# A conv on a scaled residual: tap products from the unscaled residual, scaled in the copy and added up by transposes

## The chip, the cores and the metric

The kernel runs on the 8 NeuronCores of one Trainium2 chip, one batch element per core; the cores don't exchange data. The metric is the device time of the slowest core in microseconds (us), as the median of several executions. The engines are called TensorE (PE in the profile; its weight loads are PEld), VectorE (DVE), ScalarE (ACT), GpSimd (POOL) and SyncE (SP, which here only issues DMAs).

## What is computed

Two gated layers of a Flamingo block on 128 tokens of width 128, all in float32. The part that matters here is the start of the first feed-forward part, whose input is the layer norm of the residual `x` after the first cross attention:

```python
x = x + tanh(g_xattn[0]) * xattn0(ctx, ctx, layernorm(x), mask, W_merge, b_merge)
x = x + tanh(g_ffn[0]) * ffn0(layernorm(x), ...)
...
def ffn0(x, ...):                               # x: the normalised residual, 128 tokens x 128
    xc = depthwise_causal_conv(x.T, dw_kernel) + dw_bias     # K = 3 taps, pad 2 on the left
    xc = silu(pw_w @ xc + pw_b)
    x1 = x + xc.T
    logits = x1 @ router_w.T + router_b                      # 8 experts, the top 2 are kept
    rw = softmax of the top two, else 0
    ye = silu(x1 @ expert_w.T + expert_b)                    # 8 experts, all computed
    moe_out = (sum over e of rw[e] * ye[e]) @ out_w.T + out_b
    h = rmsnorm(x1 + moe_out) * norm_w
    return h + gelu(h @ down.T + down_b) @ up.T + up_b
x = x + tanh(g_xattn[1]) * xattn1(layernorm(x), ctx, ...)
x = x + tanh(g_ffn[1]) * ffn1(layernorm(x), ...)             # 64 routed experts and a shared one
```

## The kernel before

Everything is one block of 128 x 128, so there are no loops over tokens: the program is a chain of small products, written by hand in a fixed order for each engine, with a named semaphore for each hand-over. `wait(engine, "name")` holds the engine, and all that is written behind it on that engine, until the instruction with `signal(..., "name")` has ended. `product(dst, a, b)` is a float32 matmul, with `a` loaded as the weights and `b` moving; the profile shows it as two weight loads and two passes. `keep_warm(bank, n)` is n bf16 products of constants whose result nobody reads.

The steps around the change, in the order of the chain:

1. TensorE makes the residual after the first attention twice, in two PSUM banks: as tokens x width (`x1_ps`) and turned, width x tokens (`x1T_ps`). The mean is already out of it; the scale `rstd` of the layer norm is not in it yet.
2. ScalarE squares and sums `x1_ps` (`square_sum`, L381), GpSimd raises that to the power -1/2 (`power`, L309): `ln1_rstd`. VectorE meanwhile copies `x1T_ps` to `x1_T` (L486).
3. `rstd` holds one number per token, one on each partition, but `x1_T` has the tokens along the free side. So TensorE turns it into a row that is the same on all partitions (`rstd_row_ps`, a product with `ident`), and VectorE multiplies: `u_T = x1_T * rstd_row_ps` (L490). `u_T` has two zero columns ahead, the conv's padding.
4. The depthwise conv and the pointwise product `pw_w` are one: for each tap k, `pwk[k]` is `pw_T` scaled by that tap (ScalarE, L389, three times), and three products add up in `pw_ps`, each from `u_T` moved by a column.
5. ScalarE makes `s_T = silu(pw_ps + conv_bias)` (L392), VectorE `y_T = s_T + u_T` (L502), TensorE the router's logits (`logits0_ps`, from `u_T` and from `s_T`) and the 8 experts (`ez_ps`, four chunks of 256 columns in banks 0 to 3, from `y_T` and `expT`). Each chunk's bias is put there ahead of it by a product with one row (`ones_pp`, `eb`), four such products together: called the bias group below.
6. VectorE finds the top two (L506 to L514, with a tanh on ScalarE, L394), ScalarE takes the silu of each chunk (L397), VectorE weights it (`es_w`, L519), TensorE adds up the eight turned blocks by transposing products (`is_transpose=True`, L680) into `comb_ps`.
7. Then come the rmsnorm, the gelu part, and `x2`, the residual for the second layer (`x2_ps`, `x2T_ps`). Some of its summands are put there early: `x2_ps` gets `xb` and `ctx_in` times `G` right behind the conv's products.

VectorE also has, between `u_T` and `y_T` in its order, four instructions that prepare the weights `g_ffu` (L493 to L498), which are not needed before step 7. In the profile's names of tiles the numbers are left out, so `x_T` stands for `x1_T` (and for `x2_T`), and all PSUM tiles are `bank`. L610 is the line of `product`, L623 that of `keep_warm`, L616 that of `turn`.

Of the kernel before, what the change touches and what calls it, by code (L numbers as in the profile page):

```python
# [9 lines left out]
ALU = mybir.AluOpType  # L10
ACT = mybir.ActivationFunctionType
AX_X = mybir.AxisListType.X

P = 128
# [30 lines left out]
def flamingo_core(nc, gated_in, head_in, mask, xattn0_in, conv_in, expert_T, expert_b, ffn0_in, ff_up, xattn1_in, up_w, down_w, out):  # L45

    D = P
    LK = mask.shape[1]
    E0 = expert_T.shape[1] // D
    HID = ff_up.shape[0] - 1  # L50
    KD = 3
# [17 lines left out]
    EPS_AT, MEAN_AT, DX = D, D + 1, D + 2  # L69
# [12 lines left out]
    with ExitStack() as ctx:  # L82
        def sb(name, shape, dt=F32):
            return ctx.enter_context(nc.sbuf_tensor(name, shape, dt))
# [15 lines left out]
        def part(tile, pack, name):  # L100
            return tile[:, PACKED[pack][0][name]]
# [4 lines left out]
        ctx_in = xattn0[0:LK, PACKED["xattn0"][0]["ctx"]]  # L106
        pw_T, dwk, dwb, pwb, r0_T, r0b = (part(conv, "conv", n) for n in ("pw_T", "dwk", "dwb", "pwb", "r0_T", "r0b"))
# [6 lines left out]
        ident = sb("ident", [P, P])  # L114
# [15 lines left out]
        pwk = sb("pwk", [P, KD, D])  # L130
# [10 lines left out]
        rstd = sb("rstd", [P, 5])  # L141
# [8 lines left out]
        G = sb("G", [LK, DX])  # L150
        xc = sb("xc", [P, D])
        xb = sb("xb", [P, DX])
# [7 lines left out]
        neg_bqK = sb("neg_bqK", [P, LK])  # L160

        x1_T = sb("x1_T", [P, P])
        u_T = sb("u_T", [P, KD - 1 + P])
        s_T = sb("s_T", [P, P])
        y_T = sb("y_T", [P, P])
        yb_T = sb("yb_T", [P, P])
# [8 lines left out]
        es_w = sb("es_w", [P, E0, D])  # L175
# [38 lines left out]
        bank = [ctx.enter_context(nc.psum_tensor(f"bank{n}", [P, 512], F32)) for n in range(8)]  # L214

        ksum_ps, scores_ps = bank[2][:, 0:LK], bank[3][:, 0:LK]
        ez_ps = [bank[n][:, 0:CW] for n in range(CHUNKS)]
        G_ps, rstd_row_ps, pw_ps, comb_ps = bank[4][0:LK, 0:DX], bank[4][:, 0:P], bank[4][:, 0:P], bank[4][:, 0:P]
        x1_ps, x1T_ps = bank[5][:, 0:DX], bank[6][:, 0:P]
        x2_ps, x2T_ps = x1_ps, x1T_ps  # L220
        logits0_ps, bias_ps, out_ffd_ps = bank[7][:, 0:E0], bank[3][:, 3 * P:3 * P + 1], bank[2][:, 0:HID + 1]
# [8 lines left out]
        def sem(name):  # L230
            return ctx.enter_context(nc.semaphore(name))
# [3 lines left out]
        conv_loaded, ffn0_loaded, xattn1_loaded = sem("conv_loaded"), sem("ffn0_loaded"), sem("xattn1_loaded")  # L235
# [8 lines left out]
        down_done = sem("down_done")  # L244

        once = {name: sem(name) for name in (
            "first_const ones_ready gl_ones_ready ident_ready consts_ready eps_ready uT_pad mask_ready gates_ready merge_scaled merge_gated merge_b_ready "
            "merge_b_mean_ready neg_mean_ready x_centred xb_ready xb_mean_ready pwk_ready ffd_ready g_norm_ready ffu_mean g_ffu_ready "
            "ksum_done scores_done scores_read ln0_stats ln0_mean ln0_var ln0_rstd shifted_ready att_exp att_ready KT_done V_done KT_copied V_mean "
            "V_centred G_done G_copied x1_done WK_done WK_copied bqK_copied bias_ready conv_bias_ready "  # L250
            "ln1_ssq ln1_rstd x1T_done x1T_copied rstd_row_done uT_ready pw_done silu_ready y_ready yb_ready logits0_done "
            "mid_ready tanh_ready rw_ready ez_done es_ready weighted comb_done "
# [16 lines left out]
        def wait(eng, name):  # L269
            eng.wait_ge(once[name], 1)  # L270

        def signal(instruction, name):
            return instruction.then_inc(once[name], 1)
# [22 lines left out]
        def _(pool):  # L296
            g = nc.gpsimd
# [19 lines left out]
            g.memset(rms_eps_root[:], float(RMS_EPS * D) ** 0.5).then_inc(once["consts_ready"], 1)  # L317
            for pad in (lv, top0, gv, gtop):
                g.memset(pad[:], PAD).then_inc(once["consts_ready"], 1)
            g.memset(u_T[:, 0:KD - 1], 0.0).then_inc(once["uT_pad"], 1)  # L320
            g.memset(xb[:, EPS_AT:MEAN_AT], float(LN_EPS * D) ** 0.5).then_inc(once["eps_ready"], 1)
            for tile in (gated_merge, gh, g_ffu, V_c):
                g.memset(tile[:, EPS_AT:MEAN_AT], 0.0).then_inc(once["eps_ready"], 1)
# [31 lines left out]
        def _(act):  # L355
            a = nc.scalar
# [28 lines left out]
            act.wait_ge(conv_loaded, 16)  # L385
            wait(act, "bias_ready")
            signal(a.activation(conv_bias[:], bias_ps, ACT.Identity, bias=pwb), "conv_bias_ready")
            for k in range(KD):
                a.activation(pwk[:, k, :], pw_T, ACT.Copy, scale=dwk[:, k:k + 1]).then_inc(once["pwk_ready"], 1)  # L389
            wait(act, "pw_done")  # L390
            wait(act, "conv_bias_ready")
            signal(a.activation(s_T[:], pw_ps, ACT.Silu, bias=conv_bias[:]), "silu_ready")  # L392
# [40 lines left out]
        def _(dve):  # L433
            v = nc.vector
# [47 lines left out]
            wait(dve, "G_done")  # L482
            signal(v.tensor_copy(G[:], G_ps), "G_copied")

            wait(dve, "x1T_done")
            signal(v.tensor_copy(x1_T[:], x1T_ps), "x1T_copied")  # L486
            wait(dve, "rstd_row_done")
            wait(dve, "x1T_copied")
            wait(dve, "uT_pad")
            signal(v.tensor_tensor(u_T[:, KD - 1:], x1_T[:], rstd_row_ps, ALU.mult), "uT_ready")  # L490

            dve.wait_ge(ffu_loaded, 16)
            link(v.bn_stats(ffu_bn[:], ffu[:]))  # L493
# [5 lines left out]

            wait(dve, "silu_ready")  # L500
            wait(dve, "uT_ready")
            signal(v.tensor_tensor(y_T[:], s_T[:], u_T[:, KD - 1:], ALU.add), "y_ready")  # L502

            wait(dve, "logits0_done")
            dve.wait_ge(once["consts_ready"], 5)
# [100 lines left out]
        def _(pe):  # L606
            mm = nc.tensor.matmul

            def product(dst, a_, b_, name=None, start=True, stop=True):
                last = mm(dst, a_, b_, start=start, stop=stop)  # L610
                if name:
                    signal(last, name)
                return last

            def turn(dst, src, name):
                signal(nc.tensor.transpose(dst, src, ident[:]), name)  # L616

            bf16_ones = nc.const_aps.tensor(1.0, (P, 2 * P), BF16)

            def keep_warm(spare, n):  # L620

                for _ in range(n):
                    mm(bank[spare][:, 0:2 * P], bf16_ones[:, 0:P], bf16_ones, start=True, stop=True)  # L623
# [25 lines left out]
            pe.wait_ge(conv_loaded, 16)  # L649
            product(bias_ps, pw_T, dwb, "bias_ready")  # L650
            product(logits0_ps, ones_pp[0:1, :], r0b[0:1, :], stop=False)
            keep_warm(4, 4)

            wait(pe, "ln1_rstd")
            product(rstd_row_ps, rstd[:, 1:2].broadcast_to([P, P]), ident[:], "rstd_row_done")
            pe.wait_ge(eb_loaded, 16)
            wait(pe, "scores_read")
            wait(pe, "conv_bias_ready")
            for n in range(CHUNKS):
                row = slice(n * P // CHUNKS, n * P // CHUNKS + 1)  # L660
                product(ez_ps[n], ones_pp[row, :], eb[row, :], stop=False)
            pe.wait_ge(once["pwk_ready"], 3)
            wait(pe, "uT_ready")
            for k in range(KD):
                product(pw_ps, pwk[:, k, :], u_T[:, k:k + P], "pw_done" if k == KD - 1 else None, start=k == 0, stop=k == KD - 1)
            product(logits0_ps, u_T[:, KD - 1:], r0_T, start=False, stop=False)
            product(x2_ps, ident[:], xb[:], stop=False)
            product(x2_ps, ctx_in, G[:], start=False, stop=False)

            wait(pe, "silu_ready")  # L670
            product(logits0_ps, s_T[:], r0_T, "logits0_done", start=False)
            pe.wait_ge(exp_loaded, 16)
# [4 lines left out]
            for e in range(E0):  # L677
                if e % PAIR == 0:
                    pe.wait_ge(once["weighted"], e // PAIR + 1)
                last = mm(comb_ps, es_w[:, e, :], ident[:], start=e == 0, stop=e == E0 - 1, is_transpose=True)  # L680
            signal(last, "comb_done")

            pe.wait_ge(once["ffd_ready"], 2)
# [10 lines left out]
            product(KT_ps, wk, ctx_T, "KT_done")  # L694
            product(V_ps, ctx_T, wv, "V_done")
            product(x2T_ps, ident[:], x1_T[:], stop=False)
            keep_warm(2, 2)
            wait(pe, "KT_copied")
            product(WK_ps, wq_T, KT[:])
            product(bqK_ps, bq.broadcast_to([P, P]), KT[:], "WK_done")  # L700
# [130 lines left out]
```

## Time and profile before

| | |
|---|---|
| time, median of 3 (lowest, highest) | 44.88 us (44.86, 44.92) |
| the profiled execution | 44.91 us |
| span of its slowest core (7), first to last instruction | 43.1 us |
| spans of cores 0 to 7 | 42.3, 42.5, 42.4, 42.2, 42.9, 42.0, 42.4, 43.1 us |
| busy on core 7: PE, PEld, DVE, ACT, POOL | 91%, 79%, 53%, 55%, 23% of the span |
| chain that ended last, by engine | PE 75%, DVE 9%, ACT 7%, issue 2%, POOL 1% |

The profile shows one execution, on its slowest core. All times in the rows are microseconds from the first instruction of that core. A matmul's end is modelled, so products that stream one behind the other overlap in the records, and a busy PE is not a PE at its peak; the distance between the starts of two passes tells more. 1.8 us of the 44.91 lie outside the span. The column of the granted TensorE clock stands at 1.00 for all of core 7's span.

### The profile page before, as it was taken

The numbers are of one execution on the slowest core, as the hardware profiler recorded it, in microseconds if no ns is written. First come the engines' busy times: TensorE is split into PE (matmuls) and PEld (weight loads), VectorE is DVE, ScalarE is ACT, GpSimd is POOL, SyncE is SP. The second block draws the span as 40 slices with busy tenths as digits, with TensorE's granted clock in tenths as the row PEclk, the third lists the DMA queues.
The fourth block names the chain that finished last, engine by engine and source line by source line (L and its number), as shares of the span: only waits on it lengthen the run. The fifth ranks groups of instructions, "written<-read, shape, count | busy, mean of one in ns | idle before, by whom it ended". The sixth has DMA issues, their size and how long they took to land.

```text
span 43.1 us, 842 instructions; the slowest of 8 cores (42.0 to 43.1 us)
## 1 busy us (share of the span) xinstructions
PE 39.2 (91%) x282; PEld 34.1 (79%) x282; DVE 23.0 (53%) x87; ACT 23.6 (55%) x59; POOL 10.1 (23%) x35
## 2 busy tenths in 40 slices
PE   2999999999999999999997899999999999999700
PEld 2758867999598858978566699979999999999500
DVE  2105486202637795365286249988999997000110
ACT  0490949427330999514999749699659791000000
POOL 3605530008700000130500074809180000000000
PEclk9999999999999999999999999999999999999999
DMA  0288798999999999999974100000000000000001
GB/s 0 41 251 110 111 204 250 288 265 299 261 276 313 342 338 332 332 339 370 291 323 201 65 0 8 0 0 0 15 0 0 0 0 0 0 0 0 0 8 53
DMA packets 1928, 6.13 MB, mean 142 GB/s; under 512 B 351, under 2 KB 1156, under 8 KB 1796
## 3 DMA queue, kind: packets, MB, share of 16 engines
q1 hardware_dynamic: 1636, 5.94, 47.3%
q10 hardware_dynamic: 288, 0.14, 1.1%
q8 instruction: 2, 0.03, 0.3%
q14 instruction: 2, 0.02, 0.1%
HBM read 6.02 MB, written 0.07 MB: 141 GB/s over the span
## 4 chain that ended last, share of the span: by engine, by line
PE 75%; DVE 9%; ACT 7%; issue 2%; POOL 1%; DVEq 0%
PE bank L610 31%; PE bank L748 17%; PE bank L623 15%; PE bank L741 8%; PE bank L680 3%; ACT L362 3%; DVE allowed L575 2%; ACT squares L381 2%; DVE gbest L570 2%; POOL rstd L309 1%; PE bank L616 1%; DVE x2c_total L556 1%; ACT att L416 1%; DVE x_out L603 1%; ACT sg L422 1%
## 5 line engine op out<-in xcount | busy, mean ns | idle before, releaser
L623 PE MATMUL bank<-const-bfloat16-1.0 128*128 128x256 bf16 x43 | 8.6, 357 | 0.8 <-PEq L823 0.8
L741 PE MATMUL bank<-x3c_T,up_sb 128*128 128x128 f32 x68 | 8.3, 276 | 0.0
L741 PEld LDWEIGHTS bank<-x3c_T,up_sb 128*128 128x128 f32 x68 | 7.9, 192 | 0.0
L748 PE MATMUL bank<-down_sb,hid 128*128 128x128 f32 x64 | 7.5, 275 | 0.0
L362 ACT ACT_TABLE_LOAD x5 | 6.4, 1283 | 1.7 <-PEq L823 1.6
L748 PEld LDWEIGHTS bank<-down_sb,hid 128*128 128x128 f32 x64 | 7.3, 192 | 0.0
L623 PEld LDWEIGHTS bank<-const-bfloat16-1.0 128*128 128x128 bf16 x43 | 5.1, 127 | 2.2 <-issue 0.7
L309 POOL TENSOR_TENSOR rstd<-ssq,neg_half 128x1 f32<-128x1 f32 x4 | 2.2, 560 | 15.7 <-ACT squares L381 15.7
L427 ACT ACTIVATE relu<-bank 128x512 f32<-128x512 f32 (+1 forms) x9 | 5.1, 568 | 1.5 <-PE bank L741 1.3
L595 DVE TENSOR_TENSOR hid<-sq,c_T 128x512 f32<-128x512 f32 x8 | 5.7, 759 | 0.2
L352 POOL TENSOR_TENSOR sq<-relu 128x512 f32<-128x512 f32 x3 | 3.1, 1040 | 2.6 <-ACT relu L427 2.6
L430 ACT ACTIVATE sq<-relu 128x512 f32<-128x512 f32 (+1 forms) x6 | 3.6, 596 | 0.2
L603 DVE SCALAR_TENSOR_TENSOR x_out<-bank,esum,x3s 128x128 f32<-128x128 f32 x1 | 0.4, 351 | 4.3 <-PE bank L748 4.3
L381 ACT ACTIVATE squares<-bank 128x129 f32<-128x129 f32 x4 | 1.1, 278 | 2.4 <-PE bank L610 2.4
L610 PE MATMUL bank<-expT,y_T 128*128 128x256 f32 x8 | 2.0, 388 | 0.0
L519 DVE TENSOR_TENSOR es_w<-es,rw 128x256 f32<-128x256 f32 x4 | 1.6, 426 | 0.1
L610 PEld LDWEIGHTS bank<-expT,y_T 128*128 128x128 f32 x8 | 1.4, 189 | 0.2
L397 ACT ACTIVATE es<-bank 128x256 f32<-128x256 f32 x4 | 1.5, 378 | 0.1
L680 PE MATMUL bank<-ident,es_w 128*128 128x128 f32 x8 | 1.5, 294 | 0.0
L454 DVE BATCH_NORM_STATS2 bn<-head 128x6 f32<-128x128 f32 x1 | 0.3, 294 | 2.1 <-DMA head<-head_in 2.1
L680 PEld LDWEIGHTS bank<-ident,es_w 128*128 128x128 f32 x8 | 0.8, 141 | 0.7 <-DVE es_w L519 0.5
L392 ACT ACTIVATE s_T<-bank,conv_bias 128x128 f32<-128x128 f32 x1 | 0.4, 367 | 1.4 <-PE bank L610 1.4
(191 smaller groups left out, 62.7 us busy)
## 6 DMA issues: line engine op xcount, KB each, us to landing
down_sb<-down_w SPq DMA_DIRECT2D x1, 2176.0 KB, 18.8
up_sb<-up_w SPq DMA_DIRECT2D x2, 768.0 KB, 12.0
up_sb<-up_w SPq DMA_DIRECT2D x1, 640.0 KB, 8.8
expT<-expert_T SPq DMA_DIRECT2D x1, 512.0 KB, 5.8
xattn<-xattn_in SPq DMA_DIRECT2D x1, 321.0 KB, 6.8
ffn<-ffn_in SPq DMA_DIRECT2D x1, 225.0 KB, 4.9
head<-head_in SPq DMA_DIRECT2D x1, 166.5 KB, 2.6
xattn<-xattn_in ACTq DMA_DIRECT2D x1, 128.0 KB, 3.4
```

Of the source, the lines that this page charges most:

```text
L309: signal(g.tensor_tensor(rstd[:, n:n + 1], var, neg_half[:], ALU.pow), rstd_name)
L352: g.tensor_tensor(sq[:, cols], relu[:, cols], relu[:, cols], ALU.mult).then_inc(squared_pool, 1)
L362: a.activation(unused[:, n:n + 1], neg_half[:], function)
L381: signal(a.activation(squares[:, n, :], src, ACT.Square, scale=scale, accum_out=ssq[:, n:n + 1]), name)
L427: a.activation(relu[:, cols], z_bank[n % Z_BANKS][:, 0:cols.stop - cols.start], ACT.Relu).then_inc(relu_done, 1)
L430: a.activation(sq[:, cols], relu[:, cols], ACT.Square).then_inc(squared_act, 1)
L595: v.tensor_tensor(hid[:, (n - 1) * GW:n * GW].rearrange("p (j t) -> p j t", t=P), sq[:, group_slice(n)].rearrange("p (j t) -> p j t", t=P) ...
L610: last = mm(dst, a_, b_, start=start, stop=stop)
L623: mm(bank[spare][:, 0:2 * P], bf16_ones[:, 0:P], bf16_ones, start=True, stop=True)
L680: last = mm(comb_ps, es_w[:, e, :], ident[:], start=e == 0, stop=e == E0 - 1, is_transpose=True)
L741: last = mm(dst, up_sb[:, at:at + P], x3c_T[:], start=True, stop=True)
L748: last = mm(routed_ps, hid[:, at:at + P], down_sb[:, SH + at:SH + at + P], start=n == 1 and j == 0, stop=n == GROUPS and j == JB - 1)
```

## The change

The three tap products no longer wait for the scale of the layer norm. They are made from the unscaled, turned residual `x1_T`, now loaded as the weights, with `pwk[k]` moving, so each comes out as tokens x width, one in each of three PSUM banks (`taps_ps`). There the scale is one number per partition: the copy to SBUF (`conv_taps`) multiplies by it, on ScalarE for taps 2 and 0, on VectorE for tap 1. Three transposing products then turn the copies and add them up in `pw_ps`, each into columns moved by its delay. `u_T` is still made for `y_T` and the router, and no longer has the two zero columns. `pwk` is scaled on VectorE, ahead of the copy of `x1T_ps`, and no longer on ScalarE. `rstd_row_ps` is a transposing product in a bank of its own. Four `keep_warm` products ahead of the scale's wait go; the bias group now stands behind the conv; the two early summands of `x2_ps` move to where two `keep_warm` products stood ahead of `KT_copied`.

```diff
-        u_T = sb("u_T", [P, KD - 1 + P])
+        conv_taps = sb("conv_taps", [P, KD, D])
+        u_T = sb("u_T", [P, P])
...
-        G_ps, rstd_row_ps, pw_ps, comb_ps = bank[4][0:LK, 0:DX], bank[4][:, 0:P], bank[4][:, 0:P], bank[4][:, 0:P]
+        G_ps, rstd_row_ps, pw_ps, comb_ps = bank[4][0:LK, 0:DX], bank[5][:, 2 * P:3 * P], bank[4][:, 0:P], bank[4][:, 0:P]
+        taps_ps = bank[2][:, P:2 * P], bank[6][:, P:2 * P], bank[4][:, P:2 * P]
...
             signal(a.activation(conv_bias[:], bias_ps, ACT.Identity, bias=pwb), "conv_bias_ready")
-            for k in range(KD):
-                a.activation(pwk[:, k, :], pw_T, ACT.Copy, scale=dwk[:, k:k + 1]).then_inc(once["pwk_ready"], 1)
+            wait(act, "ln1_rstd")
+            for k in (2, 0):
+                wait(act, f"tap{k}_done")
+                a.activation(conv_taps[:, k, :], taps_ps[k], ACT.Copy, scale=rstd[:, 1:2]).then_inc(once["tap_by_act"], 1)
...
             signal(v.tensor_copy(G[:], G_ps), "G_copied")
 
+            dve.wait_ge(conv_loaded, 16)
+            for k in range(KD):
+                v.tensor_scalar(pwk[:, k, :], pw_T, dwk[:, k:k + 1], None, ALU.mult).then_inc(once["pwk_ready"], 1)
             wait(dve, "x1T_done")
             signal(v.tensor_copy(x1_T[:], x1T_ps), "x1T_copied")
+            wait(dve, "ln1_rstd")
+            wait(dve, "tap1_done")
+            signal(v.tensor_scalar(conv_taps[:, 1, :], taps_ps[1], rstd[:, 1:2], None, ALU.mult), "tap_by_dve")
             wait(dve, "rstd_row_done")
             wait(dve, "x1T_copied")
-            wait(dve, "uT_pad")
-            signal(v.tensor_tensor(u_T[:, KD - 1:], x1_T[:], rstd_row_ps, ALU.mult), "uT_ready")
+            signal(v.tensor_tensor(u_T[:], x1_T[:], rstd_row_ps, ALU.mult), "uT_ready")
...
+            def turned(dst, src, start=True, stop=True):
+
+                rows = src.shape[0]
+                return mm(dst, src, ident[0:rows, 0:rows], start=start, stop=stop, is_transpose=True)
+
+            def tap(k, **group):
+                late = KD - 1 - k
+                return turned(pw_ps[:, late:], conv_taps[0:P - late, k, :], **group)
...
             product(logits0_ps, ones_pp[0:1, :], r0b[0:1, :], stop=False)
-            keep_warm(4, 4)
-
+
+            pe.wait_ge(once["pwk_ready"], 3)
+            wait(pe, "x1T_copied")
+            for k in (2, 1, 0):
+                product(taps_ps[k], x1_T[:], pwk[:, k, :]).then_inc(once[f"tap{k}_done"], 1)
             wait(pe, "ln1_rstd")
-            product(rstd_row_ps, rstd[:, 1:2].broadcast_to([P, P]), ident[:], "rstd_row_done")
+            signal(turned(rstd_row_ps, rstd[:, 1:2].broadcast_to([P, P])), "rstd_row_done")
+            pe.wait_ge(once["tap_by_act"], 1)
+            tap(2, stop=False)
+            wait(pe, "tap_by_dve")
+            tap(1, start=False, stop=False)
+            pe.wait_ge(once["tap_by_act"], 2)
+            signal(tap(0, start=False), "pw_done")
+
             pe.wait_ge(eb_loaded, 16)
...
                 product(ez_ps[n], ones_pp[row, :], eb[row, :], stop=False)
-            pe.wait_ge(once["pwk_ready"], 3)
             wait(pe, "uT_ready")
-            for k in range(KD):
-                product(pw_ps, pwk[:, k, :], u_T[:, k:k + P], "pw_done" if k == KD - 1 else None, start=k == 0, stop=k == KD - 1)
-            product(logits0_ps, u_T[:, KD - 1:], r0_T, start=False, stop=False)
-            product(x2_ps, ident[:], xb[:], stop=False)
-            product(x2_ps, ctx_in, G[:], start=False, stop=False)
-
+            product(logits0_ps, u_T[:], r0_T, start=False, stop=False)
             wait(pe, "silu_ready")
...
             product(x2T_ps, ident[:], x1_T[:], stop=False)
-            keep_warm(2, 2)
+            product(x2_ps, ident[:], xb[:], stop=False)
+            product(x2_ps, ctx_in, G[:], start=False, stop=False)
             wait(pe, "KT_copied")
```

TensorE's order between the router's bias and the first expert transpose, before the change (the names are out<-in; in brackets the semaphores that a row waits for):

```order
L623 MATMUL bank<-const-bfloat16-1.0 128x256 x4
L610 MATMUL bank<-ident,rstd 128x128 [waits ln1_rstd]
L610 MATMUL bank<-eb,ones_pp 128x256 [waits conv_bias_ready,scores_read,eb_loaded]
L610 MATMUL bank<-eb,ones_pp 128x256 x3
L610 MATMUL bank<-u_T,pwk 128x128 [waits uT_ready,pwk_ready]
L610 MATMUL bank<-u_T,pwk 128x128 x2
L610 MATMUL bank<-conv,u_T 128x8
L610 MATMUL bank<-xb,ident 128x130
L610 MATMUL bank<-G,xattn 128x130
L610 MATMUL bank<-conv,s_T 128x8 [waits silu_ready]
L610 MATMUL bank<-expT,y_T 128x256 [waits y_ready,exp_loaded]
```

The same place after the change, where `product` is L618, `turned` L629 and `keep_warm` L640:

```order
L618 MATMUL bank<-pwk,x_T 128x128 [waits x1T_copied,pwk_ready]
L618 MATMUL bank<-pwk,x_T 128x128 x2
L629 MATMUL bank<-ident,rstd 128x128 [waits ln1_rstd]
L629 MATMUL bank<-ident,conv_taps 128x128 [waits tap_by_act]
L629 MATMUL bank<-ident,conv_taps 128x127 [waits tap_by_dve]
L629 MATMUL bank<-ident,conv_taps 128x126 [waits tap_by_act]
L618 MATMUL bank<-eb,ones_pp 128x256 [waits conv_bias_ready,scores_read,eb_loaded]
L618 MATMUL bank<-eb,ones_pp 128x256 x3
L618 MATMUL bank<-conv,u_T 128x8 [waits uT_ready]
L618 MATMUL bank<-conv,s_T 128x8 [waits silu_ready]
L618 MATMUL bank<-expT,y_T 128x256 [waits y_ready,exp_loaded]
```

The three conv products stand ahead of the scale's wait instead of behind it, four transposing products with waits of their own follow, and the bias group has moved behind them.

VectorE's order from the copy of `G` to `y_T`, before the change:

```order
L483 COPY G<-bank 77x130 [waits G_done]
L486 COPY x_T<-bank 128x128 [waits x1T_done]
L490 TENSOR_TENSOR u_T<-x_T,bank 128x128 [waits uT_pad,x1T_copied,rstd_row_done]
L493 BN_STATS ffu_bn<-ffu 33x6 [waits ffu_loaded]
L494 BN_AGGR ffu_mv<-ffu_bn 33x2 [waits dve_chain]
L497 TENSOR_SCALAR g_ffu<-ffu,ffu_mv,tg 33x128 [waits gates_ready,ffu_mean]
L498 TENSOR_SCALAR g_ffu<-ffu_mv,tg 33x1
L502 TENSOR_TENSOR y_T<-s_T,u_T 128x128 [waits uT_ready,silu_ready]
```

And after it:

```order
L486 COPY G<-bank 77x130 [waits G_done]
L490 TENSOR_SCALAR pwk<-conv 128x128 [waits conv_loaded]
L490 TENSOR_SCALAR pwk<-conv 128x128 x2
L492 COPY x_T<-bank 128x128 [waits x1T_done]
L495 TENSOR_SCALAR conv_taps<-bank,rstd 128x128 [waits tap1_done,ln1_rstd]
L498 TENSOR_TENSOR u_T<-x_T,bank 128x128 [waits x1T_copied,rstd_row_done]
L501 BN_STATS ffu_bn<-ffu 33x6 [waits ffu_loaded]
L502 BN_AGGR ffu_mv<-ffu_bn 33x2 [waits dve_chain]
L505 TENSOR_SCALAR g_ffu<-ffu,ffu_mv,tg 33x128 [waits gates_ready,ffu_mean]
L506 TENSOR_SCALAR g_ffu<-ffu_mv,tg 33x1
L510 TENSOR_TENSOR y_T<-s_T,u_T 128x128 [waits uT_ready,silu_ready]
```

Four instructions are new there, three ahead of the copy of `x_T` and one between it and `u_T`; the four on `ffu` still stand between `u_T` and `y_T`.

TensorE's order at the start of step 7's second half, before the change (`KT` is the second attention's key, `x_T<-...` an early summand):

```order
L610 MATMUL bank<-head,xattn 128x77 [waits xattn1_loaded]
L610 MATMUL bank<-xattn,head 77x128
L610 MATMUL bank<-x_T,ident 128x128
L623 MATMUL bank<-const-bfloat16-1.0 128x256 x2
L610 MATMUL bank<-KT,xattn 128x77 [waits KT_copied]
L610 MATMUL bank<-KT,xattn 128x77
```

And after it:

```order
L618 MATMUL bank<-head,xattn 128x77 [waits xattn1_loaded]
L618 MATMUL bank<-xattn,head 77x128
L618 MATMUL bank<-x_T,ident 128x128
L618 MATMUL bank<-xb,ident 128x130
L618 MATMUL bank<-G,xattn 128x130
L618 MATMUL bank<-KT,xattn 128x77 [waits KT_copied]
L618 MATMUL bank<-KT,xattn 128x77
```

Two float32 products of 130 columns stand where two bf16 products of 256 did, behind the same row and ahead of the same wait.

## Rows read from the trace of the kernel before

**Rows 1.** The chain that ended last: start us, us, what

```profile
10.81 2.58 PE bank L610 x24
```

**Rows 2.** The timeline from 9 us: start us, us, engine line op out<-in

```profile
9.18 0.63 PE L610 MATMUL bank<-xattn,G 77*128 77x128 f32 x2
...
9.41 0.28 ACT L381 ACTIVATE squares<-bank 128x129 f32<-128x129 f32 x1 [1.37 <-PE bank L610]
...
9.84 0.29 DVE L486 COPY x_T<-bank 128x128 f32<-128x128 f32 x1 [1.43 <-PE bank L610]
9.86 0.58 POOL L309 TENSOR_TENSOR rstd<-ssq,neg_half 128x1 f32<-128x1 f32 x1 [3.65 <-ACT squares L381]
...
10.19 0.34 PEld L623 LDWEIGHTS bank<-const-bfloat16-1.0 128*128 128x128 bf16 x4
...
10.65 0.39 PE L610 MATMUL bank<-ident,rstd 128*128 128x128 f32 x2
```

**Rows 3.** The timeline from the bias group to the experts

```profile
10.96 0.31 PEld L610 LDWEIGHTS bank<-eb,ones_pp 1*128 1x128 f32 x8
...
11.07 0.29 DVE L490 TENSOR_TENSOR u_T<-x_T,bank 128x128 f32<-128x128 f32 x1 [0.94 <-PE bank L610]
...
11.61 0.74 PEld L610 LDWEIGHTS bank<-u_T,pwk 128*128 128x128 f32 x6 [0.33 <-issue]
11.61 0.94 PE L610 MATMUL bank<-u_T,pwk 128*128 128x128 f32 x6
...
12.06 0.20 DVE L498 TENSOR_SCALAR g_ffu<-ffu_mv,tg 33x1 f32<-33x1 f32 x1
...
12.58 0.37 ACT L392 ACTIVATE s_T<-bank,conv_bias 128x128 f32<-128x128 f32 x1 [1.40 <-PE bank L610]
...
12.98 0.29 DVE L502 TENSOR_TENSOR y_T<-s_T,u_T 128x128 f32<-128x128 f32 x1 [0.72 <-ACT s_T L392]
13.00 0.30 PEld L610 LDWEIGHTS bank<-conv,s_T 128*128 128x128 f32 x2
13.05 0.34 PE L610 MATMUL bank<-conv,s_T 128*128 128x8 f32 x2
13.39 1.59 PEld L610 LDWEIGHTS bank<-expT,y_T 128*128 128x128 f32 x8
```

**Rows 4.** The timeline: the pwk scaling on ScalarE

```profile
10.21 0.98 ACT L389 ACTIVATE pwk<-conv 128x128 f32<-128x128 f32 x3
```

**Rows 5.** The timeline: the issue of the DMA of conv, VectorE copy of G

```profile
1.63 0.43 SPq L282 DMA_DIRECT2D conv<-conv_in  x1
...
8.12 0.29 DVE L483 COPY G<-bank 77x130 f32<-77x130 f32 x1 [0.84 <-PE bank L610]
```

**Rows 6.** DMA issues: tile, queue, KB, us to landing

```profile
conv<-conv_in SPq DMA_DIRECT2D x1, 74.5 KB, 3.7
```

**Rows 7.** Groups of instructions: transposing products, xcount | busy us, mean ns | idle

```profile
L680 PE MATMUL bank<-ident,es_w 128*128 128x128 f32 x8 | 1.5, 294 | 0.0
```

**Rows 8.** The timeline: from the logits to the weighted experts

```profile
13.95 0.30 ACT L394 ACTIVATE th<-lv,mid 128x8 f32<-128x8 f32 x1 [1.00 <-DVE mid L509]
...
14.15 1.65 ACT L397 ACTIVATE es<-bank 128x256 f32<-128x256 f32 x4
14.37 0.17 DVE L514 SCALAR_TENSOR_TENSOR rw<-th,half 128x8 f32<-128x8 f32 x1
14.62 1.64 DVE L519 TENSOR_TENSOR es_w<-es,rw 128x256 f32<-128x256 f32 x4
```

**Rows 9.** The timeline around the second attention key

```profile
18.29 0.21 PEld L623 LDWEIGHTS bank<-const-bfloat16-1.0 128*128 128x128 bf16 x2
...
18.59 0.52 PEld L610 LDWEIGHTS bank<-KT,xattn 128*128 128x128 f32 x4
...
19.41 0.27 ACT L407 ACTIVATE gl_T<-bank 32x128 f32<-32x128 f32 x1 [0.87 <-PE bank L616]
...
19.95 0.29 PEld L610 LDWEIGHTS bank<-g_ffu,gl_T 33*128 33x128 f32 x2
```

More of the change, by code:

```diff
@@ L246, in flamingo_core @@
         once = {name: sem(name) for name in (
-            "first_const ones_ready gl_ones_ready ident_ready consts_ready eps_ready uT_pad mask_ready gates_ready merge_scaled merge_gated merge_b_ready "
+            "first_const ones_ready gl_ones_ready ident_ready consts_ready eps_ready mask_ready gates_ready merge_scaled merge_gated merge_b_ready "
             "merge_b_mean_ready neg_mean_ready x_centred xb_ready xb_mean_ready pwk_ready ffd_ready g_norm_ready ffu_mean g_ffu_ready "
-            "ksum_done scores_done scores_read ln0_stats ln0_mean ln0_var ln0_rstd shifted_ready att_exp att_ready KT_done V_done KT_copied V_mean "
+            "tap0_done tap1_done tap2_done tap_by_act tap_by_dve ksum_done scores_done scores_read ln0_stats ln0_mean ln0_var ln0_rstd shifted_ready att_exp att_ready KT_done V_done KT_copied V_mean "
             "V_centred G_done G_copied x1_done WK_done WK_copied bqK_copied bias_ready conv_bias_ready "
@@ L319, in _ @@
                 g.memset(pad[:], PAD).then_inc(once["consts_ready"], 1)
-            g.memset(u_T[:, 0:KD - 1], 0.0).then_inc(once["uT_pad"], 1)
             g.memset(xb[:, EPS_AT:MEAN_AT], float(LN_EPS * D) ** 0.5).then_inc(once["eps_ready"], 1)
@@ L501, in _ @@
             wait(dve, "uT_ready")
-            signal(v.tensor_tensor(y_T[:], s_T[:], u_T[:, KD - 1:], ALU.add), "y_ready")
+            signal(v.tensor_tensor(y_T[:], s_T[:], u_T[:], ALU.add), "y_ready")
             wait(dve, "logits0_done")
@@ L679, in _ @@
                     pe.wait_ge(once["weighted"], e // PAIR + 1)
-                last = mm(comb_ps, es_w[:, e, :], ident[:], start=e == 0, stop=e == E0 - 1, is_transpose=True)
+                last = turned(comb_ps, es_w[:, e, :], start=e == 0, stop=e == E0 - 1)
             signal(last, "comb_done")
```

## The prediction

> **What bounds the kernel now.** I read the chain that ended last first. From 10.81 to 13.39 us it is one piece of 24 TensorE records [rows 1], which covers the place of the change; but "PE" there only means that the records touch each other. The timeline of the same stretch says what the end waits for.
>
> The residual's pass that `square_sum` needs ends at about 9.4. ScalarE sums from 9.41, GpSimd's power runs 9.86 to 10.44, TensorE turns the scale in 10.65 to 11.04, VectorE makes `u_T` in 11.07 to 11.36 [rows 2, 3]. The conv's products could follow, but they begin at 11.61: the bias group was let in ahead of them at 10.96, and its weight loads and passes hold TensorE for 0.65 us [rows 3]. The conv takes 0.94, to 12.55; silu 12.58 to 12.95; `y_T` 12.98 to 13.27; the experts' first weight load is at 13.39 [rows 3]. So one thread leads from the scale to the experts, each link waiting for the one before, with TensorE's bias group as one link of it. Behind it everything is a chain again (silu of the chunks, weighting, rmsnorm, second attention, routing), so I take it that what the first experts' load gains goes through to the end, unless a step below eats it. All is read on core 7, which ended last.
>
> One more thing is to be read there. Two passes of 128 columns take 0.63 us at 9.18, with 0.42 for each record, and 0.39 at 10.65, with 0.27 for each: 0.21 against 0.11 from start to start [rows 2]. So the clock rose from 1.2 to 2.4 GHz at about 9.5 on this core, although the column of the granted clock says 1.00 all along. The change lies wholly behind that place.
>
> **The change, step by step.** Times are those of core 7; a hand-over costs 0.04 (12.55 to 12.58 to ScalarE, 11.04 to 11.07 to VectorE) or 0.05 to 0.12 to TensorE (silu's end 12.95 to the load at 13.00, `y_T`'s end 13.27 to the load at 13.39) [rows 3].
>
> *`pwk` on VectorE.* Three products of 128 columns from and to SBUF. The trace has none like it at that place; from below I take 0.2 each, from above ScalarE's 0.39 (three in 0.98) [rows 4]; nearest are VectorE's own 0.29 on the same shape [rows 3]. VectorE is free from 8.41 [rows 5], when the copy of `G` ends, to 9.84, when it copies `x_T` [rows 2]: 1.43 us for 0.87, at most 1.18. Its input was issued at 1.63 [rows 5] and lands 3.7 later [rows 6], at 5.3. It costs nothing. Were the cover gone, the copy of `x_T` would be late, and with it all three tap products.
>
> *The tap products.* They want the copy (ends 10.13) and TensorE behind the router's bias, where the warm-up's first load stood at 10.19 [rows 2]. So they start at 10.20. The conv's six passes say how they run: one load each 0.11 (six in 0.74, each 0.19), a first product complete after 0.94 less four times 0.11, or 0.50 [rows 3]. Taps 2, 1, 0 are there at 10.70, 10.92, 11.14. The scale is there at 10.44, so it is no longer what they wait for.
>
> *The row of the scale.* One transposing pass streams behind them; it ends 0.11 behind tap 0's last, at 11.25. In between VectorE copies tap 1, 10.95 to 11.24 (0.29 as all its copies from PSUM here). `u_T` starts at 11.28 instead of 11.07: **0.21 late**.
>
> *The copies on ScalarE.* Scaled copies of 128 columns from PSUM aren't in the trace. The square of the same shape is 0.28 [rows 2], the scaled one from SBUF 0.39 [rows 4]. I take 0.30, as the source is PSUM. Tap 2: 10.74 to 11.04. Tap 0 is the late one: 11.18 to 11.48, at most 11.57.
>
> *The transposes.* Taps 2 and 1 are turned while tap 0 is copied. Tap 0's load goes at 11.53. A transposing product's record is 0.29 in the mean of eight [rows 7]; this one starts on an idle array, so I take 0.33. The conv is complete at 11.86 instead of 12.55, 0.69 earlier; with the dear copy 11.95. Silu: 11.90 to 12.27.
>
> *`y_T`.* Silu is no longer its last input. VectorE must first do the four instructions on `ffu`, which end 1.19 behind `u_T`'s start (12.26 less 11.07) [rows 3]. With `u_T` at 11.28 they end at 12.47, and `y_T` starts at 12.50 instead of 12.98: **0.48 earlier**, not 0.68. They were hidden in the wait for silu; now they are what is late.
>
> *TensorE up to the experts.* The bias group is now behind the last tap. Before, it began 0.08 ahead of the modelled end of the product before it (10.96 against 11.04) [rows 2, 3]; so 11.78, and 0.65 more is 12.43. The two router products take four loads at 0.11: 12.87. `y_T` is ready at 12.79 and its load, at the same 0.12, goes at 12.91. So TensorE and VectorE arrive within 0.05 of each other, and the experts start at 12.91 instead of 13.39: 0.48 earlier. Two links agree, so a mistake of 0.05 in either doesn't carry far. That the early summands of `x2_ps` are gone from the silu's wait gains nothing before, since they filled an idle time.
>
> *The router.* Its second product loads at 12.65 instead of 13.00 and gives the logits 0.35 earlier, not 0.48. The top two then end at 14.19 (14.54 less 0.35) [rows 8]. The silu of chunk 0 stands behind the tanh on ScalarE and comes 0.35 earlier too; the first weighting starts at 14.27 instead of 14.62. Of the four chunks the later ones come every 0.43, and VectorE needs 0.41 for each (1.64 for four) [rows 8], so most of these 0.13 are caught up. I book 0.03.
>
> *The summands at the second key.* Two bf16 products, two loads in 0.21, make room for four loads at 0.11. `KT`'s product started its loads at 18.59, 0.30 behind the first warm-up load [rows 9]; four loads are 0.44, so it is 0.14 late. The gelu that hangs on the pass behind it runs 19.41 to 19.68, and what needs it loads at 19.95 [rows 9]: 0.27, of which 0.05 is the hand-over. The 0.14 are covered; without that cover all 0.14 would count. I book 0.02.
>
> **Sum:** 0.48 less 0.03 less 0.02 is 0.43. The profiled execution, 44.91 with a span of 43.1, becomes 44.48; it stood 0.03 above the median, so I forecast **44.45**.
>
> **A rule that speaks against it.** Four warm-up products go, and four of the passes at this place are now transposing ones. The trace has eight transposing products in step 6, with a mean record of 0.29 [rows 7]: that is near the 0.27 of the fast passes and far from the 0.42 of the slow ones [rows 2]. The keys' loads behind them, at 18.59, still go four in 0.52, 0.11 apart [rows 9]. By this the sum stands. The Trainium skill (TensorE: Matmul & The Clock Gate, Part 4: PE-mode transpose) says that transposes don't count as work for the clock in the way of other products, and don't bring the high clock themselves; by that rule the stretch would run at the low one, which is rival C below. The trace agrees only as far as these eight go: they neither ran slow nor brought it down.
>
> **The rivals.**
>
> *A. The hand-overs eat it.* The new path has two more crossings between engines, and TensorE serves three waits in turn. If each ScalarE copy takes 0.39, the hand-overs to TensorE 0.12 instead of 0.05, and the bias group begins only when the last transpose is complete, the group ends at 12.67 (12.02 and 0.65), and the experts start at 13.11; with 0.14 lost at the key the gain is 0.14: 44.74. For it: the 0.12 ahead of the experts. Against: most hand-overs are short. Chance 16%, for anything from 0.1 to 0.25.
>
> *B. More than forecast.* VectorE's block on `ffu` is quicker than before, and the bias group begins right behind the issue of the last transpose, near 11.55, instead of at its end. Then silu sets `y_T`: 12.30 instead of 12.98, 0.68 earlier, or 44.20. For it: a group of other rows of the array needn't wait for the one before it to drain. Against: it did wait at 10.96, and both must be quicker at once. Chance 8%, for over 0.55.
>
> *C. Slower: the clock falls.* If TensorE went back to 0.21 a pass behind the taps, the experts' eight passes alone, whose loads go 1.59 in all [rows 3] or 0.20 to 0.22 each, would need twice that, 1.6 more: 44.45 and 1.6 is 46.1. It decides from about a quarter of that stretch on, two slow expert passes making up for the 0.43. For it: the warm-up products gone, and a wait of about 0.2 for tap 0. Against: the bias group and eight expert passes follow at once. 5%.
>
> *D. No change.* Something that isn't in the chain, such as a later load of weights or the routing, gives the end. Against it speaks that the chain holds no DMA, from its first piece to its last: its shares by engine are in the table. With A's worst end it has 5%: 44.88.
>
> The forecast itself, a gain of 0.25 to 0.55, has 66%; its own range is 44.33 to 44.63.
>
> **How the numbers follow.** The time is that of the forecast, 44.45. Cases A and B reach from 44.2 to 44.75, which leaves out C, D and the ends of A and B, some 15 to 20%: the range is **44.20 to 44.75**. A measurement of this kernel can tell about 0.2%, or 0.09 us. Faster by more than that are the forecast, A and B: 0.90; within it is D: 0.05; slower is C: 0.05.
>
> **What would show it.** The three tap products begin at about 10.2, ahead of the end of the power; the last transpose ends at 11.9; `s_T` starts 0.6 to 0.7 earlier, `y_T` only about 0.5, directly behind the fourth `ffu` instruction and no longer behind silu; the experts' first load is 0.45 to 0.5 earlier, and the same distance stands at `comb_T`, at `x3c_T` and at the end. If `y_T` follows silu, my VectorE term is wrong; if the bias group ends well behind `y_T`, TensorE's is; if the gain shrinks between `comb_T` and `x3c_T`, the summands at the key cost; if passes stand 0.21 apart anywhere behind 10 us, it is C.

## The result, and the profile after

The change makes the kernel slower: **46.14 us** (46.13 to 46.20) against 44.87 (44.85 to 44.92), a ratio of 1.029 with a 95% interval of 1.027 to 1.031. I had forecast 44.45. The profiled execution took 46.13, with a span of 44.3 on core 7. In some executions, whatever the kernel, cores of one die are slowed by something other than what is described below; these are called disturbed, and the ratios leave out those that lost over 1.5% by it.

The cores' spans and mean granted clocks, after:

```profile
core 0: 44.2 us, clock 0.961
core 1: 41.7 us, clock 1.000
core 2: 42.2 us, clock 1.000
core 3: 41.3 us, clock 1.000
core 4: 44.3 us, clock 0.961
core 5: 41.9 us, clock 0.995
core 6: 41.5 us, clock 1.000
core 7: 44.3 us, clock 0.962
```

Five of the eight cores end at 41.3 to 42.2, where before the eight ended at 42.0 to 43.1. Three end 1.1 to 1.2 us later than the slowest before, and these three have a mean clock of 0.96. Three stretches of core 7, and two of core 2, which lost nothing (us, busy time of each engine with counts, granted clock, share of the DMA engines, GB/s):

```profile
9.50:12.90 3.40, 3.35 (x28) 2.51 (x28) 1.87 (x8) 1.64 (x6) 1.78 (x4) 1.00 0.98 280
12.90:16.30 3.40, 3.40 (x10) 2.77 (x10) 1.78 (x9) 1.46 (x4) 0.00 (x0) 0.50 1.00 310
16.30:19.70 3.40, 3.12 (x26) 2.76 (x26) 1.79 (x6) 2.61 (x7) 0.37 (x1) 1.00 1.10 352
```

```profile
9.50:12.90 3.40, 3.36 (x26) 2.50 (x26) 1.89 (x10) 1.32 (x4) 1.79 (x4) 1.00 0.99 299
12.90:16.30 3.40, 3.40 (x23) 2.54 (x22) 2.66 (x11) 3.05 (x8) 0.00 (x0) 1.00 1.07 328
```

From 12.9 to 16.3 core 7 ran at 0.50 of 2.4 GHz, so 1.2 GHz, and from 16.3 at full clock again. The column PE busy gives no warning: in the stretch ahead of the fall it reads 3.35 of 3.40, and 3.36 on core 2, which kept its clock.

What sets the cores apart in this profile is when their clock rose. The rise is read from the pace, as the column stands at 1.00 there too. The same two passes on core 7, then on core 2:

```profile
8.74 0.64 PE L618 MATMUL bank<-G,xattn 77*128 77x130 f32 x2
```

```profile
8.61 0.41 PE L618 MATMUL bank<-G,xattn 77*128 77x130 f32 x2
```

They still ran slow on cores 0, 4 and 7 (0.64 each time), the three that fell, and at 0.41 to 0.46 on the five others. Core 7 of the kernel before rose as late (0.64 at 8.74) and did not fall. The timeline of core 7 at the place of the change, the answer to [rows 2, 3]:

```profile
9.75 0.29 DVE L492 COPY x_T<-bank 128x128 f32<-128x128 f32 x1 [0.76 <-PE bank L618]
...
10.15 0.74 PEld L618 LDWEIGHTS bank<-pwk,x_T 128*128 128x128 f32 x6
...
10.74 0.75 ACT L392 ACTIVATE conv_taps<-bank,rstd 128x128 f32<-128x128 f32 x2 [0.56 <-PE bank L618]
...
10.98 0.35 DVE L495 TENSOR_SCALAR conv_taps<-bank,rstd 128x128 f32<-128x128 f32 x1 [0.94 <-PE bank L618]
...
11.16 0.71 PE L629 MATMUL bank<-ident,conv_taps 128*128 128x128 f32 x3
11.25 0.28 DVE L498 TENSOR_TENSOR u_T<-x_T,bank 128x128 f32<-128x128 f32 x1
...
11.81 0.31 PEld L618 LDWEIGHTS bank<-eb,ones_pp 1*128 1x128 f32 x8
...
11.91 0.37 ACT L395 ACTIVATE s_T<-bank,conv_bias 128x128 f32<-128x128 f32 x1 [0.42 <-PE bank L629]
...
12.23 0.20 DVE L506 TENSOR_SCALAR g_ffu<-ffu_mv,tg 33x1 f32<-33x1 f32 x1
12.35 0.27 DVE L510 TENSOR_TENSOR y_T<-s_T,u_T 128x128 f32<-128x128 f32 x1
...
12.89 3.09 PEld L618 LDWEIGHTS bank<-expT,y_T 128*128 128x128 f32 x8
...
17.99 0.29 DVE L531 COPY comb_T<-bank 128x128 f32<-128x128 f32 x1 [0.33 <-PE bank L629]
```

And the same last steps on core 2:

```profile
11.88 0.28 DVE L510 TENSOR_TENSOR y_T<-s_T,u_T 128x128 f32<-128x128 f32 x1
...
12.42 1.60 PEld L618 LDWEIGHTS bank<-expT,y_T 128*128 128x128 f32 x8
...
15.83 0.29 DVE L531 COPY comb_T<-bank 128x128 f32<-128x128 f32 x1 [0.33 <-PE bank L629]
```

And the last of them in the kernel before, on core 7:

```profile
16.79 0.29 DVE L523 COPY comb_T<-bank 128x128 f32<-128x128 f32 x1 [0.33 <-PE bank L680]
```

Up to the experts' first load core 7 did what was forecast: the conv complete at 11.87, silu at 11.91 instead of 12.58, the load at 12.89 instead of 13.39. Then the eight loads take 3.09 instead of 1.60, and from the first of them to `comb_T` pass 5.10 us, against 3.41 on core 2 and 3.40 before (13.39 to 16.79). The fall costs 1.69 there; 46.14 less 1.69 is 44.45, an estimate of the time without it.

### The profile page after: what moved, and what is told of

It reads as the page before. It is cut to its first block, busy times and chain, and to the rows that moved or that the text cites. A ratio compares the mean times of both kernels' runs of the same rounds, so it can differ in the third digit from the quotient of the medians.

```text
span 44.3 us, 838 instructions; the slowest of 8 cores (41.3 to 44.3 us)
## 1 busy us (share of the span) xinstructions
PE 40.1 (91%) x278; PEld 34.9 (79%) x278; DVE 23.9 (54%) x91; ACT 23.6 (53%) x58; POOL 10.0 (23%) x34
## 3 DMA queue, kind: packets, MB, share of 16 engines
q1 hardware_dynamic: 1636, 5.94, 46.6%
## 4 chain that ended last, share of the span: by engine, by line
PE 74%; DVE 10%; ACT 7%; issue 2%; POOL 1%; DVEq 0%
PE bank L618 33%; PE bank L770 16%; PE bank L640 13%; PE bank L763 8%; ACT L363 3%; PE bank L629 3%; DVE allowed L583 2%; ACT squares L382 2%; DVE gbest L578 1%; POOL rstd L311 1%; PE bank L624 1%; DVE es_w L527 1%; ACT es L400 1%; DVE x2c_total L564 1%; DVE x_out L611 1%
## 5 line engine op out<-in xcount | busy, mean ns | idle before, releaser
L640 PE MATMUL bank<-const-bfloat16-1.0 128*128 128x256 bf16 x37 | 7.5, 370 | 0.8 <-PEq L845 0.8
L640 PEld LDWEIGHTS bank<-const-bfloat16-1.0 128*128 128x128 bf16 x37 | 4.5, 131 | 2.2 <-issue 0.7
L618 PE MATMUL bank<-expT,y_T 128*128 128x256 f32 x8 | 3.6, 636 | 0.0
L618 PEld LDWEIGHTS bank<-expT,y_T 128*128 128x128 f32 x8 | 2.6, 335 | 0.5
L629 PEld LDWEIGHTS bank<-ident,es_w 128*128 128x128 f32 x8 | 1.0, 152 | 0.7 <-DVE es_w L527 0.5
L629 PE MATMUL bank<-ident,es_w 128*128 128x128 f32 x8 | 1.3, 280 | 0.3 <-DVE es_w L527 0.3
L363 ACT ACTIVATE unused<-neg_half 128x1 f32<-128x1 f32 x5 | 1.0, 203 | 0.1
```

The lines of the kernel that those rows point to most:

```text
L363: a.activation(unused[:, n:n + 1], neg_half[:], function)
L629: return mm(dst, src, ident[0:rows, 0:rows], start=start, stop=stop, is_transpose=True)
```

## The experiments

Two theories went in. **W:** between the late rise of the clock and the experts there is too little TensorE work left, and the four warm-up products were what kept the clock. **T:** the transposing passes are to blame, as they don't count for the clock. A third, **O**, blames the waits and the place of the bias group.

### The warm-up products back, in one block

```diff
             signal(turned(rstd_row_ps, rstd[:, 1:2].broadcast_to([P, P])), "rstd_row_done")
+            keep_warm(1, 4)
```

> The changed kernel with four warm-up products put back, behind the row of the scale, where TensorE waits for ScalarE's copies. In the changed kernel the cores whose clock rose at 9.3 to 9.5 us fell to half clock at 12.7 to 12.9 us and needed 5.64 us from y_T to comb_T instead of 3.95. Theory W (too little ordinary product work is left there, the fall costs all of it): no core's mean clock at 0.96, no span over 43, time 44.88 - 0.43 = 44.45, within 44.3 to 44.6. Theory O (the longer waits and the later bias group bring the fall, four products can't cover them): some core still at 0.96 in every run, time about 46.1.

44.53 to 44.61 in the three timed rounds, ratio 0.994 (0.993 to 0.996), and every core at 1.00 in them. The middle of the three is 44.56. W holds and O falls: the order and the semaphores are those of the change. The block does fill TensorE's wait, so this run doesn't tell the amount of work from the length of the gaps. (Its profiled execution took 71.5 us, with four cores at a mean clock of 0.54 to 0.62; why isn't known, and it isn't used.)

### Useful work in the same gap

```diff
             signal(turned(rstd_row_ps, rstd[:, 1:2].broadcast_to([P, P])), "rstd_row_done")
+            product(x2_ps, ident[:], xb[:], stop=False)
+            product(x2_ps, ctx_in, G[:], start=False, stop=False)
...
-            product(x2_ps, ident[:], xb[:], stop=False)
-            product(x2_ps, ctx_in, G[:], start=False, stop=False)
+            keep_warm(2, 2)
```

`rstd_row_ps` moves to bank 0 for it, and the bias group also waits for `uT_ready`.

> The changed kernel with the two early summands of x2_ps, four passes of 130 columns, in TensorE's wait for ScalarE's copies instead of at the second key, where the two warm-up products are back; the row of the scale sits in another bank for it. It fills the same wait as four warm-ups do, with work that is needed anyway. Theory W: no core at 0.96, time 44.4 to 44.6. Theory O: 46.1.

44.58 (44.53 to 44.62), ratio 0.995 (0.993 to 0.996), no core at 0.96; in one execution two cores have 0.977 and 0.981, and no trace of it is kept. Four passes of real work do what four warm-ups did. The block holds the taps up: on its core 4 the experts load at 13.09, 0.20 later than on core 7 of the change.

### The warm-up products gone from the kernel before

```diff
-            keep_warm(4, 4)
```

> The kernel before without its four warm-up products ahead of the scale, nothing else changed. Theory W in its strong form (these four alone keep the clock): a core at 0.96 in most runs, time 46 to 46.6. If it takes the other removed work too (summands moved, products turned into transposes): time 44.8 to 44.9, no core at 0.96.

47.53 (47.24 to 47.82), 2.4 to 3.0 us above the kernel before (44.85), worse than the whole change and than the 46 to 46.6 that I expected. Cores of the profiled execution, and a stretch of its core 5:

```profile
core 0: 42.2 us, clock 1.000
core 1: 44.4 us, clock 0.962
core 2: 45.5 us, clock 0.925
core 3: 44.6 us, clock 0.962
core 4: 42.2 us, clock 1.000
core 5: 45.4 us, clock 0.925
core 6: 45.3 us, clock 0.925
core 7: 44.4 us, clock 0.923
```

```profile
12.20:18.90 6.70, 6.70 (x26) 5.82 (x25) 3.12 (x13) 3.31 (x7) 0.00 (x0) 0.50 1.03 337
```

Six of eight cores fell, four of them to a mean of 0.92 or 0.93; on core 5 the clock stood at half for the 6.7 us shown. There isn't one new transposing pass, summand or wait in this kernel: the four products alone are enough. This is W in its strong form. The "late rise" of W isn't needed for it: core 7 here had its clock early (0.46 for the two passes, at 7.66) and was at half from about 11 to 17.6.

### Do transposing passes count?

Two replacements for `keep_warm(4, 4)` in the kernel before, four passes of 128 columns each:

```diff
-            keep_warm(4, 4)
+            for _ in range(4):
+                mm(bank[4][:, 0:P], ident[:], ident[:], start=True, stop=True, is_transpose=True)
```

```diff
-            keep_warm(4, 4)
+            for _ in range(2):
+                product(bank[4][:, 0:P], ident[:], ident[:])
```

> The kernel before with its four warm-up products replaced by four transposing passes of ident, 128 columns each and one load each, at the same place. Without the four at all it took 47.53 with the clock at half on five of eight cores. Theory T (transposing passes do not count for the clock): the same as without them, cores at 0.96 or 0.93 in every run, 46.1 to 47.8. Theory W (any pass counts, a transposing one as an ordinary one): no core below 0.99, time 44.8 to 44.9.

> The kernel before with its four warm-up products replaced by two ordinary float32 products of ident with itself: four passes of 128 columns, at the same place. Its counterpart with transposing passes differs in nothing else. Both theories: the clock stays, no core below 0.99, time 44.8 to 44.9. If it falls all the same, the amount was too small and the pair tells nothing on transposes.

With transposing passes 44.91 (ten executions, 44.85 to 44.97; ratio 1.001, 0.9996 to 1.002), no core below 0.99 in any. With ordinary ones 44.82 to 45.05 in ten executions (ratio 1.002, 1.001 to 1.004). An eleventh took 47.23, with the four cores of one die at 0.88 to 0.93; no trace of it is kept, so whether that was a fall of this kind is open. The row of the four transposing passes, and two of that kernel's cores, both with a late rise (0.64 at 8.74):

```profile
10.20 0.66 PE L653 MATMUL bank<-ident 128*128 128x128 f32 x4
```

```profile
core 4: 43.2 us, clock 1.000
...
core 7: 43.1 us, clock 1.000
```

T falls. Four float32 transposing passes held the clock as well as ordinary ones did, in a place where leaving the warm-ups out cost 2.7 us, on six cores of eight (not five, as the expectation has it). The pair ran on another chip than the kernel without the four; on the pair's chip the clock fell in all five executions of the version with the summands back (below), so that chip isn't spared. Whether transposing passes alone would also raise the clock was not tested.

### The new transposes as ordinary products

```diff
-                return mm(dst, src, ident[0:rows, 0:rows], start=start, stop=stop, is_transpose=True)
+                return mm(dst, src, ident[0:rows, 0:rows], start=start, stop=stop)
```

(in `turned`, the experts' transposes left as they are)

> The changed kernel with its four new transposing products (row of the scale, three taps) made as ordinary products with ident, two passes each, no warm-up put back. Theory T (transposing passes do not count as work for the clock, ordinary ones do): no core at 0.96; time 44.5 to 44.7, since each product has one pass of 0.11 us more on the path. Theory W in its weaker form (only the amount that went matters, and a few passes more don't make up for four warm-ups): some core still at 0.96, time 46.2 to 46.3.

```profile
10.92 0.74 PEld L629 LDWEIGHTS bank<-ident,conv_taps 128*128 128x128 f32 x6
```

44.74 in the middle of ten, ratio 0.999 (0.995 to 1.002), and no core's mean below 0.976; in the trace none fell to half. By itself this looked like a proof of T, and W in its weaker form missed here. But each turn is now two passes, six loads in 0.74 where the change had three, so it adds four passes as well, and the pair above tells the two apart.

### One part undone: the summands

```diff
             product(logits0_ps, u_T[:], r0_T, start=False, stop=False)
+            product(x2_ps, ident[:], xb[:], stop=False)
+            product(x2_ps, ctx_in, G[:], start=False, stop=False)
...
-            product(x2_ps, ident[:], xb[:], stop=False)
-            product(x2_ps, ctx_in, G[:], start=False, stop=False)
+            keep_warm(2, 2)
```

> The changed kernel with the two early summands of x2_ps back behind the router's first product, and the two warm-up products back at the second key. One part of the change undone. Theory W (amount of work between the rise of the clock and the experts): four more passes stand there, but they stand late, at 12.7 to 13.1 us of a late core, where the fall was at 12.7 to 12.9, so cores that fell still fall: 46.1 to 46.3 with cores at 0.96. If the order of the work doesn't matter, only the sum up to the experts: no core at 0.96, 44.7, the passes standing ahead of the experts for 0.2.

```profile
core 1: 43.2 us, clock 1.000
core 2: 44.6 us, clock 0.962
```

46.56 (46.37 to 46.64), ratio 1.036 (1.032 to 1.039); a core at 0.96 in every execution. With them back the clock still falls, so moving them was not the cause, and four passes as late as this don't prevent it. Moving them back costs 0.3 more by the two ratios (1.036 against 1.029). Core 1, which kept its clock, shows why: the summands hold the router's next loads from 12.76 on. I had allowed 0.2 for them; four passes are 0.45.

```profile
12.76 0.30 PEld L618 LDWEIGHTS bank<-xb,ident 128*128 128x128 f32 x2
...
13.21 0.30 PEld L618 LDWEIGHTS bank<-conv,s_T 128*128 128x128 f32 x2
```

### How little is enough, and where

```diff
             signal(turned(rstd_row_ps, rstd[:, 1:2].broadcast_to([P, P])), "rstd_row_done")
+            keep_warm(1, 1)
             pe.wait_ge(once["tap_by_act"], 1)
             tap(2, stop=False)
+            keep_warm(1, 1)
...
             signal(tap(0, start=False), "pw_done")
+            keep_warm(1, 1)
```

This is the version with three; the version with one has only the last of them.

> The changed kernel with three warm-up products, one behind the row of the scale, one behind tap 2's transpose, one behind tap 0's, each in a gap of TensorE of 0.1 to 0.2 us, instead of four in one block, which held the taps up by about 0.1. Theory W: no core below 0.99 and 44.45 to 44.55, so 0.05 to 0.1 less than with four in a block (44.59). Theory O: the place of the four ahead of the waits matters, cores at 0.96, 46.1.

> The changed kernel with only one warm-up product, behind tap 0's transpose. Theory W: one is less than the three or four that kept the clock; whether it is enough isn't known. If it is, no core below 0.99 and 44.4 to 44.5; if not, cores at 0.96 in some or all runs, and those at 46.1.

> The changed kernel with its three warm-up products once more, timed in more rounds, since it is the best so far (44.42, ratio 0.990). Theory W with my sum for the change: 44.35 to 44.5, ratio 0.989 to 0.992, no core below 0.99. If its first four times were luck: 44.55 to 44.6, as with four in a block.

With one product 46.2 to 46.33 in three executions and 44.29 in one:

```profile
core 1: 42.7 us, clock 1.000
core 2: 44.5 us, clock 0.962
```

So whether a core falls then depends on the execution, and on more than a late rise: core 1 rose as late as core 2 here (0.64 at 8.74 on both). With three: 44.42 (44.28 to 44.60), ratio **0.990** (0.987 to 0.994), no core below 0.99. The repetition fell on a chip on which both kernels were disturbed in most executions (45.51 and 46.49 in the middle; in its trace cores 4 and 5 stand at 0.81 from about 30 us on, and at 1.00 before). The three undisturbed executions of each are 44.53 to 44.67 against 44.84 to 44.94, ratio 0.994 (0.991 to 0.997). Both intervals lie below 1: this version is 0.6 to 1% faster than the kernel before. That it beats four in a block isn't shown: the block had 44.53 to 44.61 and a ratio of 0.994 too, and by the expectation for the repetition 44.42 was luck. Its late core 5:

```profile
13.05 1.60 PEld L618 LDWEIGHTS bank<-expT,y_T 128*128 128x128 f32 x8
...
16.47 0.29 DVE L531 COPY comb_T<-bank 128x128 f32<-128x128 f32 x1 [0.34 <-PE bank L629]
```

### VectorE's block out of the way

The three warm-ups, and the four `ffu` instructions around the copy of `x_T`:

```diff
+            dve.wait_ge(ffu_loaded, 16)
+            link(v.bn_stats(ffu_bn[:], ffu[:]))
+            signal(v.bn_aggr(ffu_mv[:], ffu_bn[:]), "ffu_mean")
             wait(dve, "x1T_done")
             signal(v.tensor_copy(x1_T[:], x1T_ps), "x1T_copied")
+            wait(dve, "ffu_mean")
...
```

> The same, and VectorE's four instructions on ffu no longer between u_T and y_T: two stand ahead of the copy of x_T, two behind it. My prediction's step that these four hold y_T: then y_T starts by silu, at most 0.05 to 0.1 earlier on a late core. TensorE's bias group and router products are as late as y_T was, so the experts start no earlier: time the same within 0.1, 44.35 to 44.5. If VectorE alone held the experts: 44.3 or less.

```profile
12.01 0.37 ACT L395 ACTIVATE s_T<-bank,conv_bias 128x128 f32<-128x128 f32 x1 [0.42 <-PE bank L628]
...
12.41 0.29 DVE L509 TENSOR_TENSOR y_T<-s_T,u_T 128x128 f32<-128x128 f32 x1 [0.79 <-ACT s_T L395]
...
13.10 0.19 PEld L617 LDWEIGHTS bank<-expT,y_T 128*128 128x128 f32 x1
```

Undisturbed 44.51 to 44.61, ratio 0.993 (0.990 to 0.996), the same as without (44.53 to 44.67 in the same rounds). `y_T` now follows silu by 0.03, and the experts still load at 13.10: TensorE's bias group and router products hold them.

## Why the prediction was wrong, point by point

The step that failed is the one that cost the removed warm-up products at nothing, and with it the weighing in "A rule that speaks against it": from eight transposing products at full pace I concluded "by this the sum stands". Those rows showed that transposing passes can run at the high clock. They didn't show what keeps it through the stretch ahead of them, from which four products had gone. In the kernel before, these four products alone are worth 2.7 us (47.53 against 44.85), and four of them put back into the changed kernel bring it from 46.14 to 44.56. Rival C had the place, the price (1.6; measured 1.69) and the time (46.1; measured 46.14), and 5%. My point against it, that the bias group and eight expert passes follow at once, failed: the bias group didn't save the clock, and on core 7 the experts' passes were the first to run slow. What exactly the clock follows stays open: PE busy doesn't tell core 7 from core 2, a late rise alone doesn't decide, and no run separates the amount of work from the gaps.

The rule of the Trainium skill (TensorE: Matmul & The Clock Gate, Part 4: PE-mode transpose) says that transposes don't count as work for the clock in the way of other products. The outcome was the one that I had derived from it, but the runs disagree with that reason for float32: four transposing passes kept every core at 0.99 or above (44.91), where with no passes in their place six of eight cores fell (47.53).

- *`pwk` on VectorE, hidden*: right, the copy of `x_T` came at 9.75, its inputs being there.
- *Tap products* from 10.20: they began at 10.15. *The copies on ScalarE*: 0.37 each, by the two in 0.75, not 0.30; the dear bound was the nearer. Tap 0's began at 11.12 instead of 11.18 and so ended at 11.49, 0.01 off the forecast. Tap 1 on VectorE took 0.35, not 0.29, and was covered.
- *Conv complete* at 11.86: 11.87. *Silu* 11.90: 11.91.
- *`y_T`* at 12.50, held by VectorE: 12.35. The block ends 1.18 behind `u_T` as before, but `y_T` starts before the record of the fourth instruction ends (12.43). Held by it all the same, by about 0.04: it starts 0.07 behind silu's end (12.28), and 0.03 in the version with the block out of the way.
- *Bias group* at 11.78: 11.81. *Experts' load* at 12.91: 12.89. TensorE held it, more than VectorE did: `y_T` was there at 12.62. The bias group again waited for the last transpose, so rival B's condition didn't come.
- *The router*, 0.03: where the clock didn't fall, 3.41 (core 2) and 3.42 (the version with three, core 5) pass from the experts' load to `comb_T`, against 3.40 before, so 0.01 to 0.02.
- *The key*: its loads 0.14 later against the load ahead. The rows of after, summands, key, and what needs the gelu:

```profile
19.48 0.30 PEld L618 LDWEIGHTS bank<-xb,ident 128*128 128x128 f32 x2
...
19.93 0.52 PEld L618 LDWEIGHTS bank<-KT,xattn 128*128 128x128 f32 x4
...
21.16 0.29 PEld L618 LDWEIGHTS bank<-g_ffu,gl_T 33*128 33x128 f32 x2
```

0.45 instead of 0.30 [rows 9], so 0.15. It was covered, as forecast: from `comb_T` to the last of these rows pass 3.17, against 3.16 before (16.79 to 19.95).
- *The sum*, 44.45, holds for a kernel whose clock doesn't fall, as an estimate. The slowest core of the version with three loads the experts 0.16 later than core 7 of the change, and that execution took 44.60; the one with the summands in the gap 0.20 later, and took 44.62: less these, 44.44 and 44.42. The one execution with a single warm-up and no fall took 44.29. That 46.14 less 1.69 meets the forecast to the last digit is luck.

## What to carry to other kernels

A warm-up product that stands in a gap is part of the time budget of what follows: before one is taken out, look for what else keeps TensorE at work there, on every core, and price its loss at the slow pace of the next dense stretch. "PE busy" can't answer that: it read 3.35 of 3.40 us ahead of the fall. If a change thins the work ahead of a dense stretch, try a few passes in the gaps that it opens; here one was too few, and three in gaps and four in a block were enough, with no difference between them that repeated.

## What the runs showed of the hardware

The clock fell by core, not by chip: in one execution of the change three cores stood at 0.96 and five at 0.99 or above. Which ones fell changed between executions, and in each of the six on record one to three did, so the slowest of eight showed it every time. A third level appeared too: core 3 of the kernel with ordinary turns was granted 0.81 for 4 us late in its span, with no change of the program there, and was back at 1.00 from 37.4.

```profile
33.30:37.20 3.90, 3.90 (x32) 3.90 (x31) 2.57 (x5) 1.58 (x3) 0.00 (x0) 0.81 0.00 0
```
